# Picking table rows by one-hot matmuls: two float32r parts side by side in place of three bf16 parts

**Profiler page.** The page is one execution under the profiler, slowest core; times in us unless marked ns, Lnnn a source line. Parts: engine busy times, 40 slices in busy tenths (PEclk is TensorE's granted clock), DMA queues, the critical chain, the costliest instruction groups (busy, mean ns, idle before and its releaser), DMA issues.

```text
span 80.2 us, 2169 instructions
## 1 busy us (share of the span) xinstructions
PE 72.2 (90%) x722; PEld 61.9 (77%) x724; DVE 46.3 (58%) x163; ACT 36.3 (45%) x104; POOL 51.8 (65%) x88
## 2 busy tenths in 40 slices
PE   4999998687998679999999999999999999999940
PEld 1395375356773358989999999999999999999930
DVE  1149976877899798724826795996499800000000
ACT  3986903323335934675266666855532020202040
POOL 7797734960469862867968786878810776867710
PEclk9999999999999999999999999999999999999999
DMA  1879999999610000111104400002210325283755
GB/s 22 216 223 279 326 429 428 426 417 423 251 50 8 0 0 6 33 50 56 35 13 86 114 1 13 1 0 72 59 47 3 131 69 168 65 292 95 229 195 178
DMA packets 5666, 11.04 MB, mean 138 GB/s; under 512 B 1416, under 2 KB 3788, under 8 KB 5272
## 3 DMA queue, kind: packets, MB, share of 16 engines
q1 hardware_dynamic: 3722, 8.37, 29.2%
q10 hardware_dynamic: 990, 1.46, 5.3%
q0 software_dynamic: 944, 1.08, 5.1%
HBM read 8.06 MB, written 2.84 MB: 136 GB/s over the span
## 4 chain that ended last, share of the span: by engine, by line
PE 76%; DVE 14%; ACT 3%; issue 2%; ACTq 0%; DVEq 0%
PE ps L873 23%; PE ps L839 15%; PE ps L848 14%; PE ps L674 6%; PE ps L811 5%; PE ps L710 5%; PE ps L683 4%; DVE sort_pick L1100 2%; DVE stats L951 2%; DVE wide_rows L1007 1%; DVE x L959 1%; ACT attention L662 1%; DVE attention L982 1%; DVE zmax L981 1%; ACT prob L570 1%
## 5 line engine op out<-in xcount | busy, mean ns | idle before, releaser
L626 ACT ACTIVATE act_hid<-ps,w_now 128x128 f32<-128x128 f32 x44 | 12.5, 368 | 7.5 <-PE ps L839 6.9
L527 POOL DMA_INDIRECT attention<-table_rows,tok_place x11 | 11.1, 1005 | 7.0 <-DMA table_rows<-acc 4.0
L848 PE MATMUL ps<-w_sb,act_hid 128*128 (+1 forms) x104 | 13.6, 275 | 0.0
L510 POOL DMA_INDIRECT tok_place<-row_places,tok x11 | 11.0, 998 | 3.4 <-issue 3.4
L848 PEld LDWEIGHTS ps<-w_sb,act_hid 128*128 128x128 f32 x104 | 12.6, 192 | 0.0
L839 PE MATMUL ps<-xT,w_now 128*128 x88 | 11.9, 278 | 0.1
L839 PEld LDWEIGHTS ps<-xT,w_now 128*128 128x128 f32 x88 | 10.7, 192 | 0.4 <-issue 0.3
L674 PE MATMUL ps<-zeros 128*128 128x512 bf16 x26 | 9.8, 485 | 1.2 <-DVE zeros L934 1.2
L873 PE MATMUL ps<-acc,pick 128*128 128x128 bf16 x105 | 10.9, 220 | 0.0
L873 PE MATMUL ps<-tab_rest,pick 128*128 128x128 bf16 x105 | 10.6, 218 | 0.0
L873 PE MATMUL ps<-tab_low,pick 128*128 128x128 bf16 x105 | 10.5, 218 | 0.0
(11 more groups left out here) (165 smaller groups left out, 136.5 us busy)
## 6 DMA issues: line engine op xcount, KB each, us to landing
w_sb<-w SPq DMA_DIRECT2D x1, 2064.0 KB, 12.9
w_sb<-w SPq DMA_DIRECT2D x1, 2048.0 KB, 17.3
mm_in<-x_mm SPq DMA_DIRECT2D x1, 1344.0 KB, 8.5
out<-attention ACTq DMA_DIRECT2D x5, 256.0 KB
b_sb<-b SPq DMA_DIRECT2D x1, 512.0 KB, 18.1
out<-attention SPq DMA_DIRECT2D x2, 256.0 KB
acc<-rows_by_expert SPq DMA_DIRECT2D x1, 390.0 KB, 3.1
table_rows<-acc SPq DMA_DIRECT2D x5, 64.0 KB, 1.5
```

The lines of the kernel that those rows point to most:

```text
L510: pool.indirect_dma_start(out=tok_place[:, j:j + 1], out_offset=None, in_=row_places.ap()[:, :], in_offset=bass.IndirectOffsetOnAxis(ap=to ...
L527: pool.indirect_dma_start(out=got[:, j, :], out_offset=None, in_=table_rows.ap()[:, :], in_offset=bass.IndirectOffsetOnAxis(ap=tok_place[: ...
L626: act.activation(act_hid[:, b % 2, c, :], ps_hid[b % 2][:, c, :], ACT.Gelu, bias=w1_step[b][:, F + c:F + c + 1]).then_inc(gelu_done, 1)
L848: mm = pe.matmul(ps_y[b % 2], act_hid[:, b % 2, c, :], w2_sb[:, one(b, experts[b]), c, :], start=(c == 0), stop=(c == FC - 1))
```

**Starting point.**

| what | value |
|---|---|
| median of 3 runs | 81.8 us (81.31 to 82.19) |
| profiled execution, its own time | 82.03 us |
| span of its records | 80.2 us |
| TensorE busy | 72.2 us (90%) |
| VectorE busy | 46.3 us (58%) |
| ScalarE busy | 36.3 us (45%) |
| GpSimd busy | 51.8 us (65%) |
| granted TensorE clock | 1.000 of full speed |

**Computes.**

```python
h = tok_embedding(x)                        # 128 features per token
h = h + attention(layernorm(h))             # softmax over (q - k), elementwise, times v, projected
h = h + moe_ffn(layernorm(h))               # 8 experts, the best one only, gelu, times its probability
return h                                    # [32, 128, 128], float32
```

**Change tried.** The table's tiles 0 to 4 are split into two parts in the type float32r, stored side by side (`table[:, t, 0, :]` is the rounded value, `table[:, t, 1, :]` the rest). One matmul multiplies a mask with both parts: 256 moving columns, and the two products stand next to each other in PSUM. The masks of these tiles are float32r, too, and token numbers are kept as fp32. Two jobs now fill a PSUM bank (a group), there are 12 groups over 8 banks, and the two halves of each group are added on the way out: ScalarE copies the first half, VectorE adds the second to it (`join`); for the last group VectorE does both in one reduction. The last tile, with 29 rows, keeps its three bf16 parts stacked on partitions. TensorE now picks 24 jobs and the indirect DMAs fetch 8. Masks of the first 1,024 tokens are made during the expert steps (512 of them as before, 512 more in steps 9 and 10), those of the other 2,048 tokens in two parts after the last table row; they lie in the memory of the experts' weights.

```diff
-MM_JOBS = 21
+MM_JOBS = 24
 DMA_JOBS = JOBS - MM_JOBS
+GROUP = 2
+GROUPS = MM_JOBS // GROUP
+FIRST_GROUPS = 4
+PICK_PARTS = ((0, 4 * P), (4 * P, 8 * P), (8 * P, 16 * P), (16 * P, MM_TOKENS))
+STORES = ((0, 2), (2, 4), (4, 6), (6, 8), (8, 10), (10, 11), (11, GROUPS))
+COPIES_AHEAD = (4, 4, 8, 8, 10, 11, 11)
...
+    SECOND = {9: (0, 1, 2), 10: (3, 4, 5)}
...
+        pick_late = sb("pick_late", [P, TILES - 1, LATE_TOKENS], F32R)
...
-        tab_rest = sb("tab_rest", [P, TILES, D])
...
-        tab_low = sb("tab_low", [P, TILES - 1, D], BF16)
+        table = sb("table", [P, TILES - 1, 2, D], F32R)
...
-        mm_tok = sb("mm_tok", [P, MM_TOKENS], F16)
-        pick = sb("pick", [P, TILES, MM_TOKENS], BF16)
+        mm_tok = mm_in.bitcast(F32)
+        pick_early = sb("pick_early", [P, TILES - 1, EARLY_TOKENS], F32R)
+        pick_last = sb("pick_last", [3 * QUARTER, MM_TOKENS], BF16)
...
+        ps_pick = ps.rearrange("p g (j k n) -> p g j k n", j=GROUP, k=2)
+        PICK_BANKS = (0, 1, 6, 7, 2, 3, 4, 5)
...
-        DMA_PARTS = ((0, 4), (4, 8), (8, 10), (10, DMA_JOBS))
+        DMA_PARTS = ((0, 4), (4, 6), (6, DMA_JOBS))
...
             for t in range(POOL_TILES):
                 pool.wait_ge(tab_done, t + 1)
-                pool.tensor_tensor(tab_rest[:, t, :], acc_rows[:, t, :], acc_high[:, t, :], ALU.subtract
-                                   ).then_inc(pool_rest_done, 1)
...
-                pool.tensor_tensor(tab_low[:, t, :], tab_rest[:, t, :], tab_mid[:, t, :], ALU.subtract
+                pool.tensor_copy(table[:, t, 0, :], acc_rows[:, t, :]).then_inc(pool_high_done, 1)
+                pool.wait_ge(pool_high_done, t + 1)
+                pool.tensor_tensor(table[:, t, 1, :], acc_rows[:, t, :], table[:, t, 0, :], ALU.subtract
                                    ).then_inc(pool_low_done, 1)
...
+            def copy_high(c):
+                bank = PICK_BANKS[c % len(PICK_BANKS)]
                 act.wait_ge(picked, c + 1)
...
+                act.activation(made[:, c * GROUP:(c + 1) * GROUP, :], ps_pick[:, bank, :, 0, :], ACT.Copy
+                               ).then_inc(high_copied, 1)
+
+            def store(a, b):
+                act.wait_ge(made_done, b)
+                a, b = a * GROUP, b * GROUP
                 act.dma_start(out[DMA_TOKENS:, :].rearrange("(p j) n -> p j n", p=P)[:, a:b, :],
                               made[:, a:b, :]).then_inc(out_done, 16)
...
+            def picking(groups, t, part):
...
+                for c in groups:
+                    if t == 0 and c >= len(PICK_BANKS):
+                        pe.wait_ge(made_done, c + 1 - len(PICK_BANKS))
+                    bank = PICK_BANKS[c % len(PICK_BANKS)]
+                    for i in range(GROUP):
+                        j = c * GROUP + i
+                        if last:
+                            mm = pe.matmul(ps_pick[:, bank, i, 0, :], pick_last[:, j * P:(j + 1) * P], last3[:, :],
+                                           start=False, stop=True, skip_group_check=True)
...
+                            mm = pe.matmul(ps_pick[:, bank, i, :, :], picks(t, j * P, (j + 1) * P), table[:, t, :, :],
+                                           start=(t == 0 and i == 0), stop=False, skip_group_check=True)
...
             for t in range(TILES):
-                picking((0,), t, True)
-            for c in range(1, MM_BANKS):
+                picking(range(FIRST_GROUPS), t, 1)
+            for c in range(FIRST_GROUPS, GROUPS):
+                part = 2 if c * GROUP * P < PICK_PARTS[3][0] else 3
                 for t in range(TILES):
-                    picking((c,), t, False)
+                    picking((c,), t, part)
...
+            def join(c):
...
+                if c < GROUPS - 1:
+                    dve.wait_ge(high_copied, c + 1)
+                    ins = dve.tensor_tensor(joined, joined, ps_pick[:, bank, :, 1, :], ALU.add)
+                else:
+                    dve.wait_ge(picked, c + 1)
+                    ins = dve.tensor_reduce(joined, ps_pick[:, bank].rearrange("p j k n -> p j n k"), AX.X, ALU.add)
+                ins.then_inc(made_done, 1)
...
                     if 6 <= b < 6 + PAIRS:
-                        picking(2 * (b - 6) + i, 0, FIRST_TOKENS)
+                        picking(2 * (b - 6) + i, 0)
+                for t in SECOND.get(b, ()):
+                    picking(t, 1)
...
             for t in range(TILES):
-                picking(t, FIRST_TOKENS, MM_TOKENS)
+                picking(t, 2)
+            for c in range(FIRST_GROUPS):
+                join(c)
+            for t in range(TILES):
+                picking(t, 3)
+            for c in range(FIRST_GROUPS, GROUPS):
+                join(c)
```

More of the change, by code:

```diff
@@ L14 @@
 F16 = mybir.dt.float16
+F32R = mybir.dt.float32r
 P = 128
@@ L46 @@
 DMA_TOKENS = DMA_JOBS * P
[L47 to L50, removed]
+GROUP = 2
+GROUPS = MM_JOBS // GROUP
+FIRST_GROUPS = 4
+EARLY_TOKENS = FIRST_GROUPS * GROUP * P
+LATE_TOKENS = MM_TOKENS - EARLY_TOKENS
+PICK_PARTS = ((0, 4 * P), (4 * P, 8 * P), (8 * P, 16 * P), (16 * P, MM_TOKENS))
+STORES = ((0, 2), (2, 4), (4, 6), (6, 8), (8, 10), (10, 11), (11, GROUPS))
+COPIES_AHEAD = (4, 4, 8, 8, 10, 11, 11)
 LAST_OUT = QUARTER
@@ L133, in build @@
         b_zv, b_proj, b_gate = bias3[:, 0:2 * D], bias3[:, 2 * D:3 * D], bias3[:, 3 * D:]
-        w1_sb = sb("w1_sb", [P, E, F + FC])
-        w1_now = sb("w1_now", [P, STEPS - 2, F + FC])
+        with nc.sbuf_tensor("expert_weights", [P, (E + STEPS - 2) * (F + FC) + E * FC * D], F32) as expert_weights:
+            pass
+        pick_late = sb("pick_late", [P, TILES - 1, LATE_TOKENS], F32R)
+        rest_of_weights = sb("rest_of_weights", [P, (E + STEPS - 2) * (F + FC) + E * FC * D - (TILES - 1) * LATE_TOKENS])
+        w1_all = expert_weights[:, 0:(E + STEPS - 2) * (F + FC)].rearrange("p (k n) -> p k n", n=F + FC)
+        w1_sb, w1_now = w1_all[:, 0:E], w1_all[:, E:]
         w1_step = [w1_sb[:, 0, :]] + [w1_now[:, k, :] for k in range(STEPS - 2)] + [w1_sb[:, E - 1, :]]
-        w2_sb = sb("w2_sb", [P, E, FC, D])
+        w2_sb = expert_weights[:, (E + STEPS - 2) * (F + FC):].rearrange("p (e c n) -> p e c n", c=FC, n=D)
         b2_sb = sb("b2_sb", [P, E, D])
@@ L200, in build @@
         acc_rows = acc[:, :, 0:D]
-        acc_high = acc.rearrange("p t n -> p (t n)").bitcast(BF16).rearrange("p (t n two) -> p t n two", two=2, n=WIDE)[:, :, 0:D, 1]
+        last_high = acc.rearrange("p t n -> p (t n)").bitcast(BF16).rearrange("p (t n two) -> p t n two", two=2, n=WIDE)[0:LAST, TILES - 1, 0:D, 1]
         row_id = acc[:, :, D + 1:]
@@ L207, in build @@
         y = sb("y", [P, STEPS, D])
-        tab_rest = sb("tab_rest", [P, TILES, D])
-        tab_mid = tab_rest.rearrange("p t d -> p (t d)").bitcast(BF16).rearrange("p (t d two) -> p t d two", two=2, d=D)[:, :, :, 1]
-        tab_low = sb("tab_low", [P, TILES - 1, D], BF16)
+        table = sb("table", [P, TILES - 1, 2, D], F32R)
+        last_rest = sb("last_rest", [P, D])
+        last_mid = last_rest.bitcast(BF16).rearrange("p (d two) -> p d two", two=2)[0:LAST, :, 1]
         last3 = sb("last3", [3 * QUARTER, D], BF16)
@@ L241, in build @@
         ps_y = [ps[:, i, 0:P] for i in (4, 5)]
-        PICK_BANKS = (0, 1, 6, 7, 2, 3)
+        ps_pick = ps.rearrange("p g (j k n) -> p g j k n", j=GROUP, k=2)
+        PICK_BANKS = (0, 1, 6, 7, 2, 3, 4, 5)
         phases_in, vel_loaded, scale_in, con_in, emb_in, w_in, rw_in, w1_in, w2_in, b2_in, tok_loaded, mm_loaded = (
@@ L310, in build @@
         picked = sem("picked")
+        high_copied = sem("high_copied")
         made_done = sem("made_done")
@@ L329, in build @@
         high_done = sem("high_done")
-        rest_done = sem("rest_done")
+        table_high_done = sem("table_high_done")
         mid_done = sem("mid_done")
-        low_done = sem("low_done")
-        pool_rest_done = sem("pool_rest_done")
+        table_low_done = sem("table_low_done")
+        pool_high_done = sem("pool_high_done")
         pool_low_done = sem("pool_low_done")
@@ L346, in last_rows, with picks @@
             return P if t < TILES - 1 else LAST
+        def picks(t, a, b):
+            if b <= EARLY_TOKENS:
+                return pick_early[:, t, a:b]
+            return pick_late[:, t, a - EARLY_TOKENS:b - EARLY_TOKENS]
         block = ctx.enter_context(nc.Block())
@@ L381, in _ @@
                              got[:, a:b, :]).then_inc(out_done, 16)
-            sp.wait_ge(out_done, 16 * (len(DMA_PARTS) + MM_BANKS))
+            sp.wait_ge(out_done, 16 * (len(DMA_PARTS) + len(STORES)))
         @block.gpsimd
@@ L515, in _ @@
                 pool.wait_ge(tab_done, t + 1)
-                pool.tensor_tensor(tab_rest[:, t, :], acc_rows[:, t, :], acc_high[:, t, :], ALU.subtract
-                                   ).then_inc(pool_rest_done, 1)
-                pool.wait_ge(pool_rest_done, t + 1)
-                pool.tensor_tensor(tab_low[:, t, :], tab_rest[:, t, :], tab_mid[:, t, :], ALU.subtract
```

(85 more changed lines are left out.)

**Effect.** Run time went down by 1.1%.

The changed kernel takes 80.84 us (median), the kernel before 81.75 us in the same series: a ratio of 0.9886, 95% interval 0.9850 to 0.9922, so 0.9 us less. The profiled execution took 80.81 us, its span is 79.0 us (80.2 before). TensorE is busy for 69.8 us (72.2 before), VectorE for 57.4 (46.3), GpSimd for 46.6 (51.8).

The account below looks back on a forecast made before the run. Picking on TensorE and the gathers were taken to end equally late, so both must shrink: 4.1 us less matmul work and 3.8 us fewer gathers, less mask, join and tail costs, gave 2 to 3.5 us less: 79.1 us, range 77.2 to 82.6.

Parts of the forecast that it names:

- TensorE's picking, without waits: TensorE: 120 float32r matmuls at 114 ns plus 24 bf16 at 57 ns, 15.1 us, 4.1 us less.
- TensorE's wait for the late masks: Late masks and joins run to 70.5 us, three 1.25 us groups follow; TensorE ends near 74.3 us instead of 77.1.
- from TensorE's end to the span's end: Tail after TensorE's picking: the last group's join adds about 0.2 us.
- if a float32r column costs what a bf16 column does: TensorE's picking: assumed equal column price, so 256 float32r columns take 114 ns; no row had a float32r matmul.
- The fp32 row: Rival's basis on TensorE: 111 ns per 128-column pass, so 222 ns a float32r matmul and 28 us of picking.
- The masks: VectorE after the last table row: twelve masks of about 0.75 us, four joins of 0.41, from 59.8 to 70.5 us.
- Three fewer, 3.8 us less: GpSimd's gathers: three fewer indirect DMAs at 1.25 us spacing save 3.8 us, partly eaten beside masks.
- The forecast's premise: Kernel before: picking and gathers end just as late, SyncE's last store at 78.48 us; both must shrink to gain.
- The gathers' pace beside masks: GpSimd: gathers beside masks are slower, first 1.55 us, later 0.95, eating part of their 3.8 us.
- The tail: End of the kernel: the last group's join adds about 0.2 us.
- The way to the other side: Strongest rival, TensorE: float32r at fp32 pace, picking 28 us, kernel about 90.6 us; slower overall given 0.23.

**Why the prediction was wrong.**

The direction and the range held; the size did not. The forecast was 79.1 us, 2.65 us less; the kernel got 0.9 us faster. The main cause lies behind TensorE: the gather path, whose three gathers fewer were counted as 3.8 us won, had its last store out only 1.9 us sooner and ended last; without the last two gathers the changed kernel was 0.9 us faster still (ratio 0.9773, 0.9694 to 0.9852, in place of 0.9886, 0.9850 to 0.9922). The smaller part is TensorE's own end, 2.15 us sooner and not 2.8: picking with float32r costs 122 to 126 ns a matmul and not 114, so TensorE's work fell by 2.85 us and not by 4.1, and a shorter wait for masks gave part of that back.

From the start of picking to the end of the span, the trace shows 22.4 us before and 21.2 after. Term by term:

| term | forecast | measured |
|---|---|---|
| TensorE's picking, without waits | -4.1 us | -2.85 us (19.37, from 57.79 to 77.16, to 16.5) |
| TensorE's wait for the late masks | +1.3 us | +0.7 us |
| from TensorE's end to the span's end | +0.2 us | +0.9 us (3.1 to 4.0) |
| sum | -2.6 us | -1.2 us |

(The 1.2 us are those of the two profiled executions; the timed runs, whose picking starts at different times, give 0.9.)

- **A term that was mis-sized: "if a float32r column costs what a bf16 column does".** A bf16 matmul of 128 columns took 57 ns, so 256 columns were put at 114. Measured were 122 ns in a row of 40 and 126 ns in the later groups. Up to 192 columns it is not columns that are paid: with 128 columns the same matmul took 112 ns, with 192 columns 113 ns, with 256 columns 122 ns, all at full clock. That floor is also the pace of the fp32 passes in the expert steps of the kernel before, 0.89 us for eight, 111 ns, which load 128 x 128 four-byte weights for 128 columns each. The weight loads of the float32r masks last 188 ns in the records, those of fp32 192, those of bf16 97, so a four-byte mask as the weights is the likely carrier of the floor; no run here changed the masks' type alone, so that link is argued. The Trainium skill ("TensorE: Matmul & The Clock Gate", Weight-path perf modes) says that the fast weight load is on for 128 columns of weights and types other than FP32; the records agree for fp32 and bf16, and show float32r beside fp32.
- **What the floor does not explain.** The fp32 row was at hand, but it was used for a rival only, as a price per column. Read as a floor it would not have given the 122 ns either: 112 lies under the 114 of the forecast. Forty matmuls in a row took 4.87 us and ten between bf16 ones 1.26 us, so each takes 120 ns and each unbroken run of them some 60 ns more, once (an estimate from these two sums). Why 120 and not 114, where the floor and the columns' price lie so close together, is open. The pace cost less than the 1.25 us that it took from the gain in work: with 192 columns, 113 ns a matmul, TensorE waited longer for masks and ended 16.9 us after the start of picking, in place of 17.2.
- **The masks.** Their price was right (747 ns measured, 0.75 us forecast), as was the join's (409 ns). Their wait, 1.3 us in the sum, fitted the pace that the sum assumed: with matmuls of 113 ns (192 columns) the first group with late masks alone waited for 1.2 us. TensorE was slower than that, VectorE was done with the last masks just as it came to them, and only that first group waited, for 0.7 us. That the masks were done at 70.4 us, where 70.5 was forecast, is in part luck. They began at 61.0 us and not at 59.8, as the last table row came 1.4 us later than before (59.62 against 58.18) and not 0.5; and with the joins between them they took 9.4 us and not 10.7, as five masks in a row took 3.43 us, 0.69 us each. With the late masks left out TensorE lost its wait and nothing else (16.5 us of picking in place of 17.2), but the trace ended 1.3 us sooner (19.9 us after the start of picking in place of 21.2): they held up the joins, the stores and the gathers, too.
- **The step that failed and weighed most: the gathers.** "Three fewer, 3.8 us less" counted their starts alone, at the pace of before, less some loss beside masks. The last gather started 4.1 us sooner, but its store left only 1.9 us sooner (76.28 against 78.14 us): gathers beside VectorE's masks came every 1.33 us instead of 1.26, and the last of them took 4.8 us to land where the median was 2.6. At that time ScalarE stored 512 KB of picked rows at once, since VectorE's joins had been held behind the late masks. With those two stores left out the ratio fell from 0.9886 to 0.9775; with the last two gathers left out instead, to 0.9773. Whether the stores make the gathers land late is not shown: the slowest gather took 4.0 us without those two stores, and 4.8, 5.0 and 3.3 us in three traces that have them (256, 128 and 192 columns). Why it landed late in the changed kernel is open. The forecast's premise, that both paths ended together before, could not be told from picking ending alone: with three gathers fewer the kernel before stayed at 0.9975 (0.9903 to 1.0047).
- **The gathers' pace beside masks.** Without the late masks they started 1.26 us apart and took 0.95 to 0.98 us each on GpSimd; with them 1.33 and 1.02. The Trainium skill ("GPSIMD Engine Reference", Specifications) says that GpSimd shares its SBUF interfaces with VectorE, and that they contend when VectorE's instruction runs in a 2-port mode or has two SBUF inputs. The two paces agree with such contention; in which mode the masks ran, no run here shows.
- **The tail.** The last group's reduction took 0.69 us where ScalarE's copy of a lone job took 0.28: 0.4 us, not 0.2. The rest is in the last stores: from the issue of SyncE's last one to the end of the span it was 2.06 us before (78.14 to 80.2) and 2.7 us after (76.28 to 79.0). Each queue's last store has 128 KB now and had 64 KB; with the last gathers left out, ScalarE's 128 KB alone took 2.1 us from issue (76.2) to the end (78.3). That the two stores collide shows in the same run: ScalarE's last store, issued 18.0 us after the start of picking in both traces, landed after 1.7 us without the gather store and after 2.2 us beside it. So about 0.5 of the 1.1 us by which that trace ended sooner (20.1 us after the start of picking in place of 21.2) are the collision, and the rest is the gather store's own later end; this is one trace of each.
- **The way to the other side** (float32r at the pace of fp32, 222 ns for 256 columns) did not come: a float32r matmul is one pass of 122 ns where the fp32 one takes two of 111.

**What to carry to other kernels.**

Price a short matmul by its weights as well as by its columns: look for a row with weights of the same width in bytes and take its pace as a floor, and where that floor and the columns' price lie close together (111 and 114 ns here), expect more than the larger of them (120 to 126 ns). When one path of two that end together is shortened, follow the other to its last store, with the transfers that now run beside it. Leaving the tail of one path out, in both kernels, shows in one run each which path ends last; but it takes that path's transfers away, too, so read how soon the other path's last store then lands.

**What the runs showed of the hardware that was not expected.**

- A float32r matmul with 128 x 128 weights took 112, 113 and 122 ns for 128, 192 and 256 moving columns, 40 in a row at full clock: the second 128 columns cost 10 ns.
- Leaving out half the columns made the kernel slower (84.83 us, a single run): after 4.10 us in which TensorE was busy for 3.47, the granted clock fell to 0.50 of full speed, 1.2 GHz, and a group came every 2.37 us in place of about 1.3 for the 192-column one. With 192 columns TensorE was busy for 3.58 of 4.10 us at the same place and the clock stayed at 1.00, so what brought it down is open.
- The same gather, issued 13.7 us after the start of picking beside the same stores, landed in 4.8, 5.0 and at most 3.3 us in three traces (256, 128 and 192 columns).
